# A routed convolution and a linear-attention block on one core: a new order and eight banks at the start, and attention of split operands

## The chip, the cores and the metric

The kernel runs on one core of one Trainium2 chip. The metric is the device time of one execution in microseconds (us), as the median of repeated runs. TensorE is called PE here, VectorE DVE, ScalarE ACT, GpSimd POOL, and SyncE SP; SP issues most DMAs.

## What is computed

Two residual layers over x of shape (32, 256, 28, 28), cut to what matters:

```python
# layer 0: group norm, then a convolution whose weights are mixed for each image out of 8 experts
se    = gn(x).mean(h, w)
gates = sigmoid(se @ route_w.T + route_b)                 # (32, 8)
w_dyn = (gates @ weight.T).reshape(32, 256, 256, 3, 3)
x     = x + conv3x3(gn(x), w_dyn) + bias
# layer 1: group norm, then linear attention and a 5x5 depthwise convolution of v
q, k, v = split(qkv_w @ gn(x) + qkv_b)
q, k  = feature_map(q), feature_map(k)                    # relu, square, normalised over channels
z     = mean_n(k) . q + EPS
attn  = (v k^T / N) q / z
attn  = attn / rms(attn) * norm_w
x     = x + proj_w @ (attn + dwconv5x5(v) + dwc_b) + proj_b
```

## The kernel before

The 256 channels are two halves of 128 partitions. Four stages follow each other, each a block of instructions with a queue for each engine, written out by hand and joined by semaphores. An engine executes its own queue in order, so an instruction that waits holds up all behind it.

**`routed_conv`.** Images are taken in groups of four (`GS`, group number `g`), output channels in two halves `H`. For each group and half the weights of four images are mixed. A *raw* is 128x1024 float32 of expert weights; 36 of them (18, `NCH`, for each `H`) are read once. ACT scales each by 1024 into a float16 high part (`raw_high`), and a low part follows, on DVE for even raws (one instruction, `raw_low`) and on POOL for odd ones (two: a `tensor_scalar` that scales the raw in place, and the subtraction). The pair is stored to DRAM (`store_pair`) for the later groups. High parts are made `LOOK` raws ahead of the mix that uses them; raws live in a ring of six slots (`RING`), but the last raws of `H` = 1 have only two, because the ring lies in space that the mixed weights of `H` = 1 fill. A mix (`mix`, 24 short matmuls) writes one of four PSUM banks `pm`. Three mixes make a triple: of the first two ACT and DVE take high and low parts (`taps_high`, `taps_low`), with the third DVE forms a sum and a difference in PSUM, and ACT and DVE take high and low parts of these (`sums_high`, `sums_low`). The 18 mixes for `g` = 0, `H` = 0 run before the first convolution; those for the next half run between the convolution's matmuls, one after every five units of three matmuls. Ahead of all this stand the statistics of the first four images (`bn_stats` on DVE), their standard deviation (`root`), and the gates. SP loads image and raw by turns at the start.

**`keys_and_values`.** For each image 42 float16 matmuls give keys and values of all pixels (`pk`), and 28 float32 records of PE the product of keys and values (`pv`), which DVE copies out (`product`) and SP stores to `kd`, with the column sum of the keys as column 257.

**`depthwise`.** The 5x5 convolution as matmuls. The change does not touch it.

**`attention`.** One slot of the loop handles image `s` and finishes image `r` = `s` - 1. Pixels are taken in two parts `h` of 448 and 336. In a slot PE does in turn: the mean of squares of `r` (`pz<-aq`), the queries of `s` (24 float16 matmuls, `pa<-hq`), the second half of the projection of `s` - 2 (`pb<-yh`), a turn of the depthwise result (`turned`, four or three transposes into `pd`), `spread` (the scale of each pixel to all partitions, `pb<-sh`), the normaliser (`pz<-tf,kmb`), `attended` for (m, h) = (0,0), (1,0), (0,1), (1,1) (`pa<-tf,vkf`, float32) with turns between, the sum of squares of the queries, and the first half of the projection of `r`. On ACT, `queries` takes the queries out and squares them; on DVE, `project(.., 1)` empties the two banks `pb` that `spread` then writes, `scaled`, `convolved` and `y_low` finish `r`. `attended` in the kernel before is:

```python
products(pe, pa[job[0]][:, 0:HP[h + 1] - HP[h]], [(vk[:, par, c, ch], pixels(tf, c, h)) for c in range(CC)],
         a_full[job[0]])
```

## Time and profile before

| | |
|---|---|
| median of 3 runs | 2523.56 us (2523.28 to 2525.97) |
| the profiled execution's own time | 2527.63 us |
| its span (first to last instruction) | 2525.7 us |
| busy share of the span, PE / DVE / ACT / POOL | 92% / 64% / 60% / 13% |
| mean granted clock of PE | 0.964 |
| convolution, first mix to last matmul | 28.2 to 1122 us |
| keys and values | 1147 to 1638 us |
| depthwise | 1656 to 1880 us |
| attention | 1894 to 2522 us |

A clock of 1.00 is PE's full 2.4 GHz, 0.50 is 1.2 GHz. Matmuls are pipelined: the time that one takes of PE is the distance from its start to the start of the next, not the duration in its row.

### The profile page before, as it was taken

What the parts mean: (1) busy time and instruction counts of PE and PEld (TensorE: products, weight loads), DVE (VectorE), ACT (ScalarE), POOL (GpSimd) and SP (SyncE); (2) the same over time, 40 slices, a digit from 0 to 9 for tenths busy, and PEclk for the clock granted to TensorE, in tenths of its full rate; (3) what the DMA queues carried; (4) which work ended last, traced back from release to release, by engine and by line L of the source; (5) the groups of instructions that cost most, each with busy time, mean ns of one, the idle gap of its engine ahead of it and who ended that gap; (6) DMA issues with size and microseconds to landing.
All of it is one profiled execution on the core that took longest, in us unless ns stands there. A gap on an engine that the chain in (4) does not pass through costs nothing. (4 is left out here: it accounts for less than half of the span.)

```text
span 2525.7 us, 50878 instructions
## 1 busy us (share of the span) xinstructions
PE 2319.1 (92%) x19130; PEld 1538.0 (61%) x19130; DVE 1624.0 (64%) x2945; ACT 1523.9 (60%) x2824; POOL 336.3 (13%) x196
## 2 busy tenths in 40 slices
PE   2579999999999999987999999978879999999998
PEld 2346666666666666644666666678875556555554
DVE  6677777777777777737777777611114666666665
ACT  5756666666666665526777777611116667667664
POOL 5752222222222222200000000000000000000000
PEclk7689999999999999998999999989989999999998
DMA  7748576757575756424665666779965555555553
GB/s 283 262 176 283 206 252 203 252 203 249 206 249 198 245 209 219 163 85 166 200 205 193 197 201 210 283 302 423 424 279 187 198 194 192 192 194 200 189 190 124
DMA packets 195062, 561.36 MB, mean 222 GB/s; under 512 B 13777, under 2 KB 96210, under 8 KB 190674
## 3 DMA queue, kind: packets, MB, share of 16 engines
q1 hardware_dynamic: 185746, 510.89, 56.7%
q0 software_dynamic: 9152, 48.17, 5.3%
q8 instruction: 117, 1.92, 0.3%
q14 instruction: 47, 0.39, 0.1%
HBM read 387.78 MB, written 171.22 MB: 221 GB/s over the span
## 5 line engine op out<-in xcount | busy, mean ns | idle before, releaser
L748 PE MATMUL pc<-xh,wdh 128*128 128x392 f16 x1536 | 510.2, 332 | 12.8 <-issue 6.5
L748 PE MATMUL pc<-xl,wdh 128*128 128x392 f16 x1536 | 510.2, 332 | 0.0
L748 PE MATMUL pc<-xh,wdl 128*128 128x392 f16 x1536 | 509.5, 332 | 0.0
L693 PEld LDWEIGHTS pm<-bg,wr 128*128 128x128 f16 x6456 | 227.4, 99 | 87.8 <-issue 32.9
L693 PE MATMUL pm<-bg,wr 128*128 128x64 f16 x6456 | 237.4, 195 | 44.1 <-DVE pm L538 32.1
L531 DVE SCALAR_TENSOR_TENSOR wdl<-pm,wdh 128x512 f16<-128x512 f32 x192 | 131.8, 688 | 168.8 <-ACT sm L409 93.6
L1214 PE MATMUL pq<-dq,tz 128*128 128x224 f32 x1024 | 206.5, 366 | 35.4 <-issue 18.0
L557 DVE SCALAR_TENSOR_TENSOR xg<-pc,xg 128x392 f32<-128x392 f32 x384 | 204.4, 560 | 52.7 <-PE pc L748 44.0
L1214 PEld LDWEIGHTS pq<-dq,tz 128*128 128x128 f32 x1024 | 202.2, 199 | 39.9 <-issue 19.9
L334 POOL TENSOR_TENSOR xl<-xw,xh 128x1568 f16<-128x1568 f32 x64 | 189.4, 2959 | 213.7 <-ACT xh L451 213.5
L748 PEld LDWEIGHTS pc<-xh,wdl 128*128 128x128 f16 x1536 | 150.9, 98 | 108.6 <-issue 4.8
L748 PEld LDWEIGHTS pc<-xh,wdh 128*128 128x128 f16 x1536 | 151.9, 99 | 105.5 <-issue 11.5
L417 ACT ACTIVATE wdh<-pm 128x512 f16<-128x512 f32 x192 | 104.2, 594 | 182.3 <-DVE pm L538 178.9
L748 PEld LDWEIGHTS pc<-xl,wdh 128*128 128x128 f16 x1536 | 150.4, 98 | 88.0 <-issue 4.1
L791 PE MATMUL pv<-kv 128*128 128x257 f32 x896 | 199.5, 379 | 0.8 <-ACT kv L951 0.8
L791 PE MATMUL pa<-tf,vkf 128*128 128x336 f32 (+1 forms) x512 | 192.8, 500 | 0.0
L791 PEld LDWEIGHTS pv<-kv 128*128 128x128 f32 x896 | 169.2, 189 | 28.7 <-ACT kv L951 1.2
L791 PE MATMUL pk<-wh,hh 128*128 128x512 f16 x448 | 170.8, 381 | 12.7 <-DVE pbc L1079 9.0
L791 PE MATMUL pk<-wl,hh 128*128 128x512 f16 x448 | 170.6, 381 | 0.0
L791 PE MATMUL pk<-wh,hl 128*128 128x512 f16 x448 | 170.5, 381 | 0.0
L1240 DVE COPY ot<-pq 128x448 f32<-128x448 f32 x64 | 40.0, 625 | 202.2 <-PE pq L1214 202.2
L1231 ACT ACTIVATE ot<-pq 128x448 f32<-128x448 f32 x64 | 36.9, 577 | 210.5 <-PE pq L1214 210.5
(160 smaller groups left out, 4233.5 us busy)
## 6 DMA issues: line engine op xcount, KB each, us to landing
wr<-wpair SPq DMA_DIRECT2D x252, 512.0 KB, 4.0
tz<-gd SPq DMA_DIRECT2D x16, 2112.0 KB, 14.1
vd<-dt SPq DMA_DIRECT2D x32, 1024.0 KB, 6.3
dq<-vd SPq DMA_DIRECT2D x8, 4096.0 KB, 29.7
od<-ot SPq DMA_DIRECT2D x8, 3584.0 KB, 20.2
hq<-hd SPq DMA_DIRECT2D x32, 896.0 KB, 4.9
tz<-od SPq DMA_DIRECT2D x32, 896.0 KB, 4.9
x1s<-xg POOLq DMA_DIRECT2D x64, 392.0 KB, 3.7
```

Source lines behind the costliest of these rows:

```text
L334: pool.tensor_tensor(xl[:, i, c, :, 1:1 + IMG, :], xw[:, :, :, :], xh[:, i, c, :, 1:1 + IMG, :], ALU.subtract).then_inc(xl_ok, 1)
L417: act.activation(wdh[:, H, PH * cd + k], pm[bank][:, :].rearrange("p (b m) -> p b m", b=GS), ACT.Copy, scale=0.5 / GSC).then_inc(mix_hi, 1)
L531: dve.scalar_tensor_tensor(wdl[:, H, PH * cd + 3 * pos], pm[bank][:, :].rearrange("p (b m) -> p b m", b=GS), 1.0 / GSC, wdh[:, H, PH * cd ...
L557: last = dve.scalar_tensor_tensor(pixels[:, :, odd], pc[k][:, 0:NT], signs[odd] / WS, pixels[:, :, odd], ALU.mult, ALU.add)
L693: last = pe.matmul(dst, w[:, wk, jb * P:(jb + 1) * P], bg[:, gk].rearrange("p (b j) -> p b j", b=GS), start=(n == 0 and jb == 0), stop=(n ...
L748: last = pe.matmul(pc[k][:, 0:NT], wk[:, H, PH * cd + k, i, :], xk[:, i, c, k, dy:dy + IMG, :], start=(cd == 0 and wk is wdh and xk is xh) ...
L791: last = pe.matmul(bank, w, m, start=(n == 0), stop=(n == len(terms) - 1))
L1214: last = pe.matmul(bank[:, k * B * NB:(k + 1) * B * NB], tz[:, u % TB, ch % TC, P * b:P * b + P], dq[:, q % 2, :, ch % QW, b:b + NB], star ...
L1231: act.activation(*pair(n), ACT.Copy).then_inc(act_free, 1)
L1240: dve.tensor_copy(*pair(n)).then_inc(dve_free, 1)
```

## The change

At the start: SP loads the four images first and the raws behind them. `LOOK` goes from 4 to 5. For an odd raw ACT now scales the raw in place, waits for that, and takes the high part; POOL only subtracts. ACT takes `sums_high` of a triple one step later, and `high` (the float16 copy of a transformed image) a triple later. The first 18 mixes use eight banks, the four `pm` and the four of the convolution, `pc`. In all mixes the bank of the first of a triple is free once its low part is taken, no longer with the sum of the triple.

In attention: the product of keys and values is stored as a rounded part and a remainder, both of type float32r (twice the bytes), and its column sum apart in `km`. ACT makes a float32r high part `th` of the squared queries, DVE the remainder `tl`, and `attended` is three products of float32r for each c. The slot's order changes on PE, ACT and DVE.

```diff
-LOOK = 4
+LOOK = 5
...
+        def bank(g, H, m):
+            if isinstance(g, int) and g == 0 and not H:
+                return (pm + pc)[m % 8]
+            return pm[(NCH * H + m) % 4]
+
+        def freed(g, H, m):
+            return NCH * (2 * g + H) + 3 * (m // 3) + (1, 3, 2)[m % 3]
...
             for i in range(GS):
                 sp.dma_start(xg[:, i], image(i)).then_inc(x0_in[i], 16)
-                load_raw(i)
...
-            for r in range(GS, RING):
+            for r in range(RING):
                 load_raw(r)
...
             def raw_low(r):
                 pool.wait_ge(hi_ok, r + 1)
-                pool.tensor_scalar(raw(r), raw(r), WS, None, ALU.mult).then_inc(lo_step, 1)
-                pool.wait_ge(lo_step, r // 2 + 1)
                 pool.tensor_tensor(pair(r)[:, 1], raw(r), pair(r)[:, 0], ALU.subtract).then_inc(lo_pool, 1)
...
-                act.activation(pair(r)[:, 0], raw(r), ACT.Copy, scale=WS).then_inc(hi_ok, 1)
+                if r % 2:
+                    step(act.activation(raw(r), raw(r), ACT.Copy, scale=WS))
+                act.activation(pair(r)[:, 0], raw(r), ACT.Copy, scale=1.0 if r % 2 else WS).then_inc(hi_ok, 1)
...
-                if i % 2 and i < LOOK:
-                    raw_low(i - 1)
...
             variance(0)
+            raw_low(0)
             scales(0)
+            raw_low(2)
             gates(0)
+            raw_low(4)
...
                 for c in range(CC):
                     dve.wait_ge(v_full[c], s + 1)
-                    last = dve.tensor_copy(vk[:, par, c], pv[c][:, 0:C + 1])
-                    last.then_inc(v_free[c], 1)
+                    step(dve.tensor_copy(vk[:, par, 0, c], pv[c][:, 0:C]))
+                    dve.tensor_tensor(vk[:, par, 1, c], pv[c][:, 0:C], vk[:, par, 0, c], ALU.subtract)
+                    dve.tensor_copy(kv_sum[:, par, c:c + 1], pv[c][:, C:C + 1]).then_inc(v_free[c], 1)
...
+            def queries_high(s, h):
+                act.wait_ge(tf_ok, 4 * s + 2 * h + 1)
+                act.activation(both(th, h), both(tf, h), ACT.Copy).then_inc(tf_ok, 1)
...
                 if live:
                     queries(s, 0)
+                    queries_high(s, 0)
                     queries(s, 1)
+                    queries_high(s, 1)
                     queries_square(s)
+                    attended(s, par, 0)
                 if before:
                     y_high(r, rp, 0)
                 if live:
-                    attended(s, par, 0)
                     root(s)
...
+            def queries_low(s, h):
+                dve.wait_ge(tf_ok, 4 * s + 2 * h + 2)
+                dve.tensor_tensor(both(tl, h), both(tf, h), both(th, h), ALU.subtract).then_inc(tl_ok, 1)
...
-                products(pe, pa[job[0]][:, 0:HP[h + 1] - HP[h]], [(vk[:, par, c, ch], pixels(tf, c, h)) for c in range(CC)],
-                         a_full[job[0]])
+                pe.wait_ge(tl_ok, 2 * s + h + 1)
+                products(pe, pa[job[0]][:, 0:HP[h + 1] - HP[h]], [t for c in range(CC) for t in pairs(
+                    vk[:, par, 0, c, ch], vk[:, par, 1, c, ch], pixels(th, c, h), pixels(tl, c, h))], a_full[job[0]])
```

The order on ACT at the start of the program, before the change (`wr` and `wdl` from `wr` or `wdh` are high parts of raws, `sd` is `root`, `gate` the gates, `wdh<-pm` taps of the first mix):

```order
L398 ACTIVATE wr<-wr 128x1024 x2
L398 ACTIVATE wdl<-wdh 128x1024 x2
L455 ACT_TABLE_LOAD
L455 ACTIVATE sd<-tm 128x8
L459 ACT_TABLE_LOAD
L459 ACTIVATE gate<-pc,hb 128x4
L398 ACTIVATE wdl<-wdh 128x1024
L406 ACTIVATE wdh<-pm 128x512
```

And now:

```order
L414 ACTIVATE wr<-wr 128x1024
L467 ACT_TABLE_LOAD
L467 ACTIVATE sd<-tm 128x8
L413 ACTIVATE wr<-wr 128x1024
L414 ACTIVATE wr<-wr 128x1024
L414 ACTIVATE wdl<-wdh 128x1024
L471 ACT_TABLE_LOAD
L471 ACTIVATE gate<-pc,hb 128x4
L413 ACTIVATE wdh<-wdh 128x1024
L414 ACTIVATE wdl<-wdh 128x1024 x2
L413 ACTIVATE wdh<-wdh 128x1024
L414 ACTIVATE wdl<-wdh 128x1024
```

Before, five high parts stood ahead of the first taps. Now six do, and three in-place scalings (L413) with them; the root stands behind one high part and not behind four.

The order on PE in a slot of attention, from the spread on, before the change:

```order
L1570 MATMUL pb<-sh,sl 128x224 x6
L1570 MATMUL pb<-sh,sl 128x112 x2
L1537 MATMUL pz<-tf,kmb 32x224 x8
L791 MATMUL pa<-tf,vkf 128x448 x2
L1556 MATMUL pd<-idm,tz 128x128 x4
L791 MATMUL pa<-tf,vkf 128x448 x2
L1537 MATMUL pz<-sq,kc 32x224 x8
L1556 MATMUL pd<-idm,tz 128x128 x3
L791 MATMUL pa<-tf,vkf 128x336 x2
```

And now, from the second group of the spread on (`th` and `tl` are the parts of the queries):

```order
L1612 MATMUL pb<-sh,sl 128x112 x2
L807 MATMUL pa<-th,vkf 128x448
L807 MATMUL pa<-tl,vkf 128x448
L807 MATMUL pa<-th,vkf 128x448 x2
L807 MATMUL pa<-tl,vkf 128x448
L807 MATMUL pa<-th,vkf 128x448 x2
L807 MATMUL pa<-tl,vkf 128x448
L807 MATMUL pa<-th,vkf 128x448 x2
L807 MATMUL pa<-tl,vkf 128x448
L807 MATMUL pa<-th,vkf 128x448
L1598 MATMUL pd<-idm,tz 128x128 x4
L1578 MATMUL pz<-tf,kmb 32x224 x8
```

The normaliser moved behind the first two jobs of `attended`, which moved ahead of it and now follow the spread at once.

The order on DVE in the same slot, from the split of the scale to the last convolved part, before the change (`pb` at 336 is `project(.., 1)`, `tz<-tz,col,pb` is `scaled`, `tz<-pd,tz` is `convolved`):

```order
L1440 TENSOR_TENSOR sh<-sf,sh 128x224
L1471 SCALAR_TENSOR_TENSOR tz<-pb,tz 128x336 x2
L1447 SCALAR_TENSOR_TENSOR tz<-tz,col,pb 128x448 x2
L1447 SCALAR_TENSOR_TENSOR tz<-tz,col,pb 128x336 x2
L1456 SCALAR_TENSOR_TENSOR tz<-pd,tz 128x448
L1456 SCALAR_TENSOR_TENSOR tz<-pd,tz 128x448
L1456 SCALAR_TENSOR_TENSOR tz<-pd,tz 128x336
L1460 TENSOR_TENSOR yl<-tz,yh 128x2x448
```

And now:

```order
L1472 TENSOR_TENSOR sh<-sf,sh 128x224
L1505 SCALAR_TENSOR_TENSOR tz<-pb,tz 128x336
L1492 TENSOR_TENSOR tl<-tf,th 128x2x448
L1505 SCALAR_TENSOR_TENSOR tz<-pb,tz 128x336
L1479 SCALAR_TENSOR_TENSOR tz<-tz,col,pb 128x448 x2
L1488 SCALAR_TENSOR_TENSOR tz<-pd,tz 128x448
L1479 SCALAR_TENSOR_TENSOR tz<-tz,col,pb 128x336 x2
L1488 SCALAR_TENSOR_TENSOR tz<-pd,tz 128x448
L1492 TENSOR_TENSOR tl<-tf,th 128x2x336
L1488 SCALAR_TENSOR_TENSOR tz<-pd,tz 128x336
L1496 TENSOR_TENSOR yl<-tz,yh 128x2x448
```

The first remainder `tl` stands between the two instructions that empty the banks of the spread, the second one ahead of the third `convolved`.

## Rows read from the trace of the kernel before

**Rows 1.** Busy time of each engine by stretch, with clock and DMA share

```profile
core 0: us, PE busy (x) PEld busy (x) DVE busy (x) ACT busy (x) POOL busy (x), PEclk, DMA share, GB/s
28.20:94.20 66.00, 23.88 (x432) 22.47 (x432) 43.86 (x60) 46.12 (x68) 46.95 (x18) 0.55 0.69 248
94.20:188.70 94.50, 72.28 (x709) 45.24 (x710) 71.11 (x102) 56.30 (x86) 59.48 (x26) 0.84 0.56 200
1894.20:2502.00 607.80, 603.64 (x4222) 356.98 (x4226) 371.17 (x652) 418.11 (x669) 0.00 (x0) 1.00 0.54 191
```

**Rows 2.** Timeline of the start: us of start, us, engine, line, [idle before]

```profile
16.16 1.97 DVE L617 BATCH_NORM_STATS2 xs<-xg 128x6 f32<-128x392 f32 x4 [1.26 <-DMA xg<-in_x]
19.18 0.71 DVE L622 BATCH_NORM_AGGREGATE st<-xs 128x2 f32<-128x12 f32 x8
28.23 2.72 PE L693 MATMUL pm<-bg,wr 128*128 128x64 f16 x48 [2.04 <-DVE bg L598]
```

**Rows 3.** ACT by line, 28 to 94.2 us: busy, mean ns, idle before

```profile
L398 ACT ACTIVATE wdl<-wdh 128x1024 f16<-128x1024 f32 x9 | 9.5, 1058 | 0.9 <-ACT jk L422 0.9
L417 ACT ACTIVATE wdh<-pm 128x512 f16<-128x512 f32 x10 | 5.4, 594 | 11.0 <-DVE pm L538 11.0
```

**Rows 4.** Timeline, POOL and DVE side by side at 31.8 us

```profile
31.82 2.77 POOL L351 TENSOR_SCALAR wdh<-wdh 128x1024 f32<-128x1024 f32 x1 [7.73 <-ACT wdl L398]
...
33.57 1.23 DVE L523 SCALAR_TENSOR_TENSOR wr<-wr 128x1024 f16<-128x1024 f32 x1
```

**Rows 5.** Waits, 94.2 to 188.7 us: us in total, times, longest

```profile
PE pm L693 <- DVE pm L538: 11.5, 3, 4.2
```

**Rows 6.** Timeline of POOL, 160 to 190 us, three of its rows

```profile
170.59 2.77 POOL L351 TENSOR_SCALAR wr<-wr 128x1024 f32<-128x1024 f32 x1 [7.31 <-ACT wr L398]
173.44 2.14 POOL L353 TENSOR_TENSOR wr<-wr 128x1024 f16<-128x1024 f32 x1
...
182.80 2.77 POOL L351 TENSOR_SCALAR wr<-wr 128x1024 f32<-128x1024 f32 x1 [6.67 <-ACT wr L398]
```

**Rows 7.** The page's costliest groups: the mixes over the whole kernel

```profile
L693 PE MATMUL pm<-bg,wr 128*128 128x64 f16 x6456 | 237.4, 195 | 44.1 <-DVE pm L538 32.1
```

**Rows 8.** Timeline of DVE in keys and values, 1303 to 1314 us

```profile
1303.55 0.69 DVE L987 SCALAR_TENSOR_TENSOR kv<-pk,bkb 128x512 f32<-128x512 f32 x1 [0.24 <-PE pk L791]
...
1313.50 0.42 DVE L1023 COPY vk<-pv 128x257 f32<-128x257 f32 x1 [0.73 <-PE pv L791]
```

**Rows 9.** Timeline of PE in one slot of attention

```profile
2196.41 0.98 PE L1537 MATMUL pz<-aq,kc 128*32 128x224 f32 x16
...
2202.89 0.31 PE L791 MATMUL pb<-yh,wl 128*128 128x336 f16 x1
...
2203.03 0.64 PE L1556 MATMUL pd<-idm,tz 128*128 128x128 f32 x4
2203.50 0.84 PE L1570 MATMUL pb<-sh,sl 128*128 128x224 f16 x8
...
2205.18 1.77 PE L791 MATMUL pa<-tf,vkf 128*128 128x448 f32 x4
2206.93 0.76 PE L1556 MATMUL pd<-idm,tz 128*128 128x128 f32 x4
...
2210.51 1.30 PE L791 MATMUL pa<-tf,vkf 128*128 128x336 f32 x4
...
2211.64 0.52 PE L1556 MATMUL pd<-idm,tz 128*128 128x128 f32 x3
...
2215.49 0.98 PE L1537 MATMUL pz<-aq,kc 128*32 128x224 f32 x16
```

**Rows 10.** Timeline of ACT and DVE in the same slot

```profile
2200.54 1.04 ACT L1357 ACTIVATE tf<-tf,col 128x896 f32<-128x896 f32 x1
...
2202.38 0.51 DVE L1471 SCALAR_TENSOR_TENSOR tz<-pb,tz 128x336 f32<-128x336 f32 x1 [1.71 <-PE pb L791]
...
2211.13 1.08 DVE L1460 TENSOR_TENSOR yl<-tz,yh 128x896 f16<-128x896 f32 x1
...
2214.27 0.76 ACT L1383 ACTIVATE aq<-tz 128x672 f32<-128x672 f32 x1
```

More of the change, by code:

```diff
@@ L237, in job, with had_bank, by_image @@
             return PH * (2 * GS * g + GS * H + i)
-        def place(g, H, m):
-            n = NCH * H + m
-            return n % 4, 2 * NCH // 4 * g + n // 4
+        def bank(g, H, m):
[4 more added lines that the diff above has]
+            return NCH * (2 * g + H) + 3 * (m // 3) + (1, 3, 2)[m % 3]
+        def had_bank(g, H, m):
+            n = NCH * H + m
+            if isinstance(g, int) and g == 0 and n < NCH + 4:
+                last = m - 8 if n < NCH else [k for k in range(NCH) if k % 8 == n % 4][-1]
+                return (0, 0, last) if last >= 0 else None
+            return (g, H, m - 4) if m >= 4 else (g, 0, NCH + m - 4) if H else (g - 1, 1, NCH + m - 4)
+        def by_image(tile):
+            return tile[:, :].rearrange("p (b m) -> p b m", b=GS)
         def group(g, H, cd):
@@ L282, in load_w @@
             def load_w(g, H, m):
-                slot, times = place(g, H, m)
+                slot = (NCH * H + m) % 4
                 if isinstance(g, int) and g == 1 and not H and m < 4:
@@ L405, in taps_high @@
                     act.wait_ge(p_out[cd], 16 * SLOT.count(cd))
-                last = act.activation(wdh[:, H, PH * cd + 3 * pos], pm[bank][:, :].rearrange("p (b m) -> p b m", b=GS),
-                                      ACT.Copy, scale=1.0 / GSC)
+                last = act.activation(wdh[:, H, PH * cd + 3 * pos], by_image(bank(g, H, m)), ACT.Copy, scale=1.0 / GSC)
                 if pos == 0:
-                    last = act.activation(sm[:, :], pm[bank][:, :], ACT.Copy)
+                    need(act, sum_ok, group(g, H, cd))
+                    last = act.activation(sm[:, :], bank(g, H, m)[:, :], ACT.Copy)
                 last.then_inc(mix_hi, 1)
             def sums_high(g, H, cd):
-                first, times = place(g, H, 3 * cd)
-                act.wait_ge(m_free[first], times + 1)
+                act.wait_ge(sum_ok, group(g, H, cd) + 1)
                 for k, m in ((1, 3 * cd + 2), (2, 3 * cd + 1)):
-                    bank, _ = place(g, H, m)
-                    act.activation(wdh[:, H, PH * cd + k], pm[bank][:, :].rearrange("p (b m) -> p b m", b=GS),
-                                   ACT.Copy, scale=0.5 / GSC).then_inc(mix_hi, 1)
+                    act.activation(wdh[:, H, PH * cd + k], by_image(bank(g, H, m)), ACT.Copy, scale=0.5 / GSC).then_inc(mix_hi, 1)
             def moments(dst, src, sync):
@@ L459, in gates @@
                 act.activation(gate[:, :], pgate, ACT.Tanh, scale=0.5, bias=hb[:, :]).then_inc(gate_ok, 1)
-            for r in range(LOOK):
+            raw_high(0)
+            root(0)
+            for r in (1, 2):
                 raw_high(r)
-            root(0)
             gates(0)
+            for r in range(3, LOOK):
+                raw_high(r)
             for m in range(NCH):
@@ L677, in mix @@
             def mix(g, H, m):
-                slot, times = place(g, H, m)
                 if isinstance(g, int) and g == 0:
@@ L682, in mix @@
                 else:
-                    pe.wait_ge(w_in[slot], 16 * (times - 2 * NCH // 4 + 1))
-                    w = wr[:, slot]
+                    n = NCH * H + m
+                    pe.wait_ge(w_in[n % 4], 16 * (2 * NCH // 4 * (g - 1) + n // 4 + 1))
+                    w = wr[:, n % 4]
                 if m == 0 and H == 0:
                     pe.wait_ge(bg_ok, g + 1)
-                k, times = place(g, H, m)
-                need(pe, m_free[k], times)
-                bank = pm[k][:, :].rearrange("p (b m) -> p b m", b=GS)
+                if had_bank(g, H, m):
+                    pe.wait_ge(m_free, freed(*had_bank(g, H, m)))
+                out = by_image(bank(g, H, m))
                 for jb in range(8):
-                    dst = bank[:, :, jb * JB:(jb + 1) * JB]
+                    dst = out[:, :, jb * JB:(jb + 1) * JB]
                     for n, (wk, gk) in enumerate(((0, 0), (0, 1), (1, 0))):
@@ L715, in weights @@
             def weights(g, H, k):
-                if k in (0, 3):
-                    pe.wait_ge(mix_lo, 2 * group(g, H, CC * 3 - 1) + (2 if k else 1))
-                else:
-                    bank, times = place(g, H, NCH - k)
-                    pe.wait_ge(m_free[bank], times + 1)
+                if k == 3:
+                    pe.wait_ge(mix_lo, group(g, H, CC * 3))
+                else:
+                    pe.wait_ge(m_free, freed(g, H, NCH - (k or 3)))
             def phase(g, H):
@@ L733, in phase @@
                                 weights(g, H, k)
+                            if isinstance(g, int) and g == 0 and not H and not i and not k:
+                                pe.wait_ge(m_free, freed(0, 0, NCH - 3))
                             pe.wait_ge(conv_out, job(g, H, i) + k + 1)
@@ L1240, in _, with attention @@
                 dve.tensor_copy(*pair(n)).then_inc(dve_free, 1)
-def attention(nc, x1s, hd, kd, od, out, col, wh, wl, kc, idm, pbc, tz, od_out):
+def attention(nc, x1s, hd, kd, km, od, out, col, wh, wl, kc, idm, pbc, tz, od_out):
     ov = out.rearrange("b (c p) h w -> b p c (h w)", c=CC)
@@ L1492, in slot @@
                 if not (isinstance(s, int) and s < 2):
-                    project(s - 2, par, 1)
+                    project(s - 2, par, 1, (0,))
+                if live:
+                    queries_low(s, 0)
+                if not (isinstance(s, int) and s < 2):
+                    project(s - 2, par, 1, (1,))
                 if before:
                     scaled(r, rp, 0)
+                    convolved(r, rp, 0, 0)
                     scaled(r, rp, 1)
-                    convolved(r, rp, 0, 0)
                     convolved(r, rp, 1, 0)
+                if live:
+                    queries_low(s, 1)
+                if before:
                     convolved(r, rp, 0, 1)
@@ L1609, in slot @@
                 if live:
-                    attended(s, par, 1, 0)
+                    pe.wait_ge(tf_ok, 4 * s + 3)
+                    need(pe, ms_free, s)
+                    quarters(0, lambda c: kmb[:, c], tf, kz_full)
                     pe.wait_ge(tsq_ok, s + 1)
```

90 lines of the change are left out of this document (46 added, 44 removed).

## The prediction

> **What bounds the kernel now.** I read the profile by stage, as the shares of busy time mix stages with different limits. The stretches [rows 1] show three different things. From the first mix to the first convolution (66.0 us) PE is busy for 23.9 us at half clock; ACT, DVE and POOL are busy for 44 to 47 us each and none is full, so a chain of waits between them sets the pace. In the first half of group 0 (94.5 us) PE is busy for 72.3 us at a clock of 0.84 and still waits for mixes. In attention PE is busy for 603.6 of 607.8 us at full clock, so PE's own work is the bound, and ACT (69%) and DVE (61%) have room. The timeline of one slot of attention [rows 9] then shows what that work is: a slot lasts 2215.49 - 2196.41 = 19.08 us.
>
> **Attention, PE's work.** One job of `attended` on 336 pixels takes 2211.64 - 2210.51 = 1.13 us and one on 448 pixels 1.75 us [rows 9]. A float16 matmul of 336 columns takes 2203.03 - 2202.89 = 0.14 us in the same rows, which is one pass at one column a cycle; so 448 columns take 0.187 us. The float32 job of 336 pixels is 8 such passes (two c, four each). By passes a job of 448 is 1.50 us; the second of the two stands between that and 1.75. The four jobs are thus 1.13 x 2 + 1.50 + 1.75, 5.5 us, and up to 5.8; I take 5.6. After the change they are 24 float32r matmuls. No row shows that type. Its lower bound is the float16 pass: 12 x 0.187 + 12 x 0.14 = 3.9 us, which saves 1.7. Its upper bound is float32's own four passes for each matmul, 24 x 4 passes, 15.8 us, which costs 10. Between them stands the load of the weights, which are of four bytes now: the nearest row is the turn, four single-pass matmuls of 128 columns with float32 weights in 2203.50 - 2203.03 = 0.47 us, 0.12 us each with load and all. That is less than 0.14, so the loads stay hidden, and I take one pass: 1.65 us less a slot, 17.43 in place of 19.08.
>
> The Trainium skill (FP8 and Floating Point Precision, TensorE Precision Notes) says the same of float32, four passes, and has the reduced form read four bytes and truncate them. The rule that speaks against the change is in its page TensorE: Matmul & The Clock Gate (Weight-path perf modes, and LDWEIGHTS): the fast weight load is not for 4-byte weights, and a plain load takes the columns over 1.2 GHz, 107 ns for 128. By it the sum stays the same, since 107 ns is under a matmul of 140; it would bite only if loads of this type took longer than a matmul.
>
> **Attention, what the new order waits for.** I laid the durations of the rows along the new order, in us from the start of a slot. ACT has squared the first part at 2200.54 + 1.04, that is 5.2 [rows 10]; the high part costs about 1.0 (as long as that square), so `th` is there at 6.2. DVE has emptied the first bank at 2202.38 + 0.51, that is 6.5; the remainder costs 1.08, as the subtraction of 896 elements in [rows 10], so `tl` is there at 7.6, and only then comes the second bank: 8.1. PE reaches the spread at 7.1 [rows 9]. Its first half writes the first bank, to 7.5; the second half must wait for the second bank until 8.1. That is a new stall of about 0.6 us in each slot, and `attended` right behind it waits for nothing more. Further on: both jobs are done at 10.8, the squares of the result at 12.3 on ACT, `y_high` of the first part at 13.3; DVE fits the second remainder in at 12.9, `y_low` at 15.3, the last `convolved` at 15.7; behind it `y_high` of the second part at 16.5, the last two results out at 17.3 and their square (0.76, [rows 10]) at about 18.05. (All are instructions of 0.4 to 1.1 us like those in [rows 10].) PE's next slot begins with this square. Before, it ended at 2214.27 + 0.76, 0.46 us ahead of need. Now PE's work with its stall ends at 17.43 + 0.6 = 18.03 and the square comes at 18.05: the two limits meet at **18.1 us a slot**. Over the 31 slots that hold both images that is 31 x 0.98 = **30 us less**. With no stall it would be 31 x 1.65 = 51; with ACT's and DVE's chain 0.5 us longer, 15.
>
> **Keys and values.** DVE does two steps more for each c (a subtraction of 256 columns and a copy of one, with a wait between), about 0.6 us each, 1.2 us an image. The cover is the four banks ahead: DVE catches up with PE in each image and waits for it for 0.24 us [rows 8], and the second copy waits 0.73 us for the product, so part of the first c's cost falls into a wait. I cost it at nothing; without that cover it would be at most 1.2 x 32 = 38 us. The extra store of `km` on SP and the doubled `kd` stand in a stretch with the DMA engines under two thirds busy: nothing.
>
> **The start.** The last statistics of image 3 start at 16.16 us, when its data come, and the aggregate at 19.18, behind a `raw_low` [rows 2]. Three raws (1.6 of 4.8 MB) no longer stand ahead of image 3, so both come 4 to 5 us earlier. One `raw_low` (1.23 us, [rows 4]) now stands in front of the scales. The first mix, at 28.23, comes at about 24. But its taps on ACT stand behind one more high part and three scalings of 1.06 us [rows 3]: I count **2 us**. Then the 66 us up to the first convolution: ACT waited 11.0 us for the sums [rows 3], which now come a step later, and other waits fall to the eight banks. On the other side it gets some seven in-place scalings of 1.06 us and their waits, 8 us. Its 46.1 us [rows 1] become 54; with 6 or 7 of waits left it is 61: **5 us less**.
>
> **First half of group 0.** PE waited 11.5 us for the sum (L538) to free a bank [rows 5]; that bank is now free before. But DVE is busy for 71 of 94.5 us there and nearly all the time in the first part, so I count half, 5. Near the end each odd raw takes a full turn of its slot: 182.80 - 170.59 = 12.2 us from one POOL scaling to the next [rows 6]. The 2.77 us of POOL go and 1.06 of ACT with a wait come: 1.7 us less for each of three turns, 5. Together **10 us**. In the later groups the mixes' waits for that sum (32.1 us in the whole kernel, [rows 7]) are mostly those above; the second bank of a triple frees where it did: **3 us**.
>
> What POOL's scaling did to DVE is a place where page and row differ. DVE's `raw_low`, which reads two SBUF tensors, ran 1.23 us in the middle of a POOL `tensor_scalar` [rows 4], its usual time: no blocking, so I count nothing for it. The Trainium skill (SBUF — State Buffer, shared port pair) has a GpSimd operation that reads SBUF block such a DVE operation for the whole of its length. By it the start would gain some 4 us more.
>
> **Sum.** 30 + 2 + 5 + 10 + 3 = 50 us. The profiled execution took 2527.63 us itself, 4.1 above the median; 50 less is 2477.6 for it, and **2474 us** for the median. What a measurement of this kernel can tell from no change is about 0.2%, 5 us.
>
> **Rivals.**
> - *PE alone sets attention.* If the second bank is emptied in time, or the high part is quicker, slots take 17.43 us: 51 + 20, 2453 us. For it: ACT and DVE have a third of room [rows 1]. Against it: three instructions stand in front of that bank. Chance 0.17.
> - *The gain is mostly lost to waits or to loads.* If a load of float32r weights takes longer than the matmul that should hide it, or ACT's chain is 0.5 us longer, attention gives 15 or less; with the start at 20 that is 2489, with a start at 10, 2499. Against it: 0.12 us in the turn. Chance 0.22.
> - *POOL's lock.* The removed scalings free DVE at the start, 4 us more: 2470. [rows 4] speak against it. Chance 0.06.
> - *Slower: float32r in more than one pass.* Attended breaks even when a float32r matmul takes 5.6/24 = 0.23 us in the mean; at two passes (0.33) a slot costs 7.9 - 5.6 = 2.3 us more plus the stall: 31 x 2.9 = 90 us, less 20, 2594 us. At four passes it is over 2800. No row excludes it; chance 0.04.
>
> The forecast itself, attention at 23 to 38 us and the rest at 12 to 26, has 0.51; its own range is 2460 to 2489. For the 8 in 10 it must reach into the first two rivals: 2450 to 2498. Faster by over 0.2%: 0.94; within: 0.02; slower: 0.04.
>
> **What the profile after would show.** A float32r matmul every 0.14 and 0.19 us, with no gap for loads. In each slot of attention a wait of PE of about 0.6 us inside the spread, for DVE's emptying of `pb`, and a slot of 18.1 us. A small or no wait at the first square of the next slot. Keys and values with an unchanged period. The first mix near 24 us, the first convolution near 87, and no mix that waits for the sum; on POOL turns of 10.5 us in place of 12.2 at the end of the ring. The prediction is wrong if the float32r rate is not one pass, if DVE falls behind in keys and values, or if ACT with its added scalings paces the first 100 us without a gain.

## The result, and the profile after

The changed kernel takes 2486.99 us (median of 4 runs, 2486.07 to 2488.52), the kernel before 2523.47 (2523.28 to 2525.97): a ratio of 0.9854 with a 95% interval of 0.9838 to 0.9869, 36.5 us less. The forecast was 2474, in a range of 2450 to 2498. The profiled execution after took 2486.07 us, 0.9 under its median, where that of before was 4.2 over its own; so the two traces differ by 41.2 us of span (2525.7 and 2484.5), against 50 forecast for traces.

The same three stretches as in [rows 1], now in the trace of after (columns as there):

```profile
24.20:93.60 69.40, 20.35 (x433) 19.16 (x434) 50.39 (x61) 54.86 (x78) 28.25 (x12) 0.66 0.74 268
93.60:178.80 85.20, 66.79 (x686) 42.17 (x687) 61.70 (x97) 63.71 (x92) 34.45 (x16) 0.89 0.60 217
1885.40:2477.00 591.60, 572.34 (x4527) 404.08 (x4528) 435.59 (x733) 471.78 (x736) 0.00 (x0) 0.99 0.61 211
```

The first stretch has grown, from 66.0 to 69.4 us; the forecast had it at 61. The second fell from 94.5 to 85.2. The timeline of the start beside [rows 2]:

```profile
14.30 0.71 DVE L634 BATCH_NORM_AGGREGATE st<-xs 128x2 f32<-128x12 f32 x8
...
24.21 2.72 PE L708 MATMUL pm<-bg,wr 128*128 128x64 f16 x48 [3.67 <-DVE bg L612]
...
26.76 0.58 ACT L421 ACTIVATE wdh<-pm 128x512 f16<-128x512 f32 x1
```

The aggregate comes 4.9 us earlier and the first mix 4.0. Where the other time went, read as positions in the two traces (first matmul of each stage):

| | before | after | difference |
|---|---|---|---|
| first convolution | 94.24 | 93.57 | -0.7 |
| first `pk` of keys and values | 1146.59 | 1131.72 | -14.9 |
| first depthwise `pq` | 1655.78 | 1646.63 | -9.2 |
| first `pa` of attention | 1894.20 | 1885.42 | -8.8 |
| end of the span | 2525.7 | 2484.5 | -41.2 |

These positions come from one execution of each kernel, and they scatter: in the six traces that have the changed convolution as it is (after and five of the runs below) the first `pk` starts between 1131.4 and 1136.3 us. After is at the early end of that.

Three things stand in the table: nearly nothing is won up to the first convolution, 5.7 us are lost between the first `pk` and the depthwise stage, and attention with the end gives 32.4.

One slot of attention on PE, the counterpart of [rows 9]:

```profile
2190.76 0.98 PE L1578 MATMUL pz<-aq,kc 128*32 128x224 f32 x16
...
2197.85 0.55 PE L1612 MATMUL pb<-sh,sl 128*128 128x224 f16 x4
2198.70 0.47 PE L1612 MATMUL pb<-sh,sl 128*128 128x224 f16 x4 [0.30 <-DVE tz L1505]
2198.98 0.45 PE L807 MATMUL pa<-th,vkf 128*128 128x448 f32 x1
2199.27 0.37 PE L807 MATMUL pa<-tl,vkf 128*128 128x448 f32 x1
2199.48 0.58 PE L807 MATMUL pa<-th,vkf 128*128 128x448 f32 x2
2199.89 0.37 PE L807 MATMUL pa<-tl,vkf 128*128 128x448 f32 x1
...
2208.86 0.98 PE L1578 MATMUL pz<-aq,kc 128*32 128x224 f32 x16
```

The slot is 2208.86 - 2190.76 = 18.10 us, and its wait stands where it was forecast, in the middle of the spread: between its two halves lie 0.85 us, 0.38 without a wait (four of the eight matmuls, half of the 0.77 us of [rows 9]), so 0.47. The three matmuls from 2199.27 to 2199.89 take 0.62 us: 0.207 each. DVE and ACT in the same slot:

```profile
2196.72 0.51 DVE L1505 SCALAR_TENSOR_TENSOR tz<-pb,tz 128x336 f32<-128x336 f32 x1 [1.39 <-PE pb L807]
2197.15 1.08 DVE L1492 TENSOR_TENSOR tl<-tf,th 128x896 fp32r<-128x896 f32 x1
2198.15 0.50 DVE L1505 SCALAR_TENSOR_TENSOR tz<-pb,tz 128x336 f32<-128x336 f32 x1
```

```profile
2207.96 0.76 ACT L1413 ACTIVATE aq<-tz 128x672 f32<-128x672 f32 x1
```

The second bank is emptied behind `tl`, at 2198.65, and PE goes on at 2198.70. The last square ends at 2208.72, 0.14 us ahead of its use.

What held the first 70 us shows in the waits of PE and of SP, 20 to 94 and 24 to 94 us (total, times, longest):

```profile
PE pm L708 <- POOL wdl L367: 29.8, 3, 14.1
PE pc L708 <- POOL wdl L367: 7.7, 1, 7.7
PE pc L764 <- DVE wdl L546: 7.5, 1, 7.5
```

```profile
SPq L316 <- ACTq L435: 37.9, 4, 11.0
```

PE waits for POOL's remainders, L367 (`raw_low` of the odd raws). SP stands at its staging loads (L316), each of which waits for ACT's work on the one before. POOL's own timeline:

```profile
48.99 2.96 POOL L350 TENSOR_TENSOR xl<-xw,xh 128x1568 f16<-128x1568 f32 x1 [9.90 <-ACT xh L463]
51.90 2.12 POOL L367 TENSOR_TENSOR wdl<-wdh,wdl 128x1024 f16<-128x1024 f32 x1
53.98 2.46 POOL L367 TENSOR_TENSOR wr<-wr 128x1024 f16<-128x1024 f32 x1
...
79.46 2.96 POOL L350 TENSOR_TENSOR xl<-xw,xh 128x1568 f16<-128x1568 f32 x1 [11.90 <-ACT xh L463]
```

POOL is not busy, it stands: the subtraction for `xl` waits 9.9 and 11.9 us for ACT's `high`, with remainders behind it that PE wants. The change moved `high` a triple later in ACT's list and left `low` where it was in POOL's.

### The profile page after: what moved, and what is told of

Its sections match the earlier page's. It is cut to its first block and busy times, and to the rows that moved or that the text cites. A ratio compares the mean times of both kernels' runs of the same rounds, so it can differ in the third digit from the quotient of the medians.

```text
span 2484.5 us, 52134 instructions
## 1 busy us (share of the span) xinstructions
PE 2263.7 (91%) x19386; PEld 1572.6 (63%) x19386; DVE 1701.6 (68%) x3137; ACT 1591.9 (64%) x2906; POOL 283.9 (11%) x178
## 5 line engine op out<-in xcount | busy, mean ns | idle before, releaser
L764 PE MATMUL pc<-xh,wdh 128*128 128x392 f16 x1536 | 508.4, 331 | 30.5 <-DVE mt L588 10.5
L708 PE MATMUL pm<-bg,wr 128*128 128x64 f16 x6360 | 231.1, 194 | 19.4 <-DVE wdl L559 14.4
L1235 PE MATMUL pq<-dq,tz 128*128 128x224 f32 x1024 | 204.9, 364 | 42.1 <-DMA dq<-vd 22.2
L764 PEld LDWEIGHTS pc<-xh,wdh 128*128 128x128 f16 x1536 | 151.2, 98 | 122.5 <-issue 18.8
L1252 ACT ACTIVATE ot<-pq 128x448 f32<-128x448 f32 x64 | 36.9, 576 | 215.7 <-PE pq L1235 215.7
L807 PE MATMUL pa<-th,vkf 128*128 128x336 f32 (+1 forms) x512 | 156.3, 358 | 3.5 <-DVE tl L1492 3.5
```

What stands on the lines that cost most here:

```text
L708: last = pe.matmul(dst, w[:, wk, jb * P:(jb + 1) * P], bg[:, gk].rearrange("p (b j) -> p b j", b=GS), start=(n == 0 and jb == 0), stop=(n ...
L764: last = pe.matmul(pc[k][:, 0:NT], wk[:, H, PH * cd + k, i, :], xk[:, i, c, k, dy:dy + IMG, :], start=(cd == 0 and wk is wdh and xk is xh) ...
L807: last = pe.matmul(bank, w, m, start=(n == 0), stop=(n == len(terms) - 1))
L1235: last = pe.matmul(bank[:, k * B * NB:(k + 1) * B * NB], tz[:, u % TB, ch % TC, P * b:P * b + P], dq[:, q % 2, :, ch % QW, b:b + NB], star ...
L1252: act.activation(*pair(n), ACT.Copy).then_inc(act_free, 1)
```

## Experiments

In each, the median of up to five runs is set against runs of the kernel before on the same chip. "Over after" compares the ratios: after has 0.9854.

**The two halves apart.** `routed_conv` of before (with `LOOK = 4`) in the changed kernel, and the other way round.

> The convolution is that of before (its first loads, four mixing banks, look-ahead 4); keys and values, depthwise and attention are those of the changed kernel. From the two traces attention gives 32.4 us, and 5.7 us are lost between the last matmul of keys and values and the first of the depthwise stage. If the two parts don't touch each other: first mix again at 28.2 us, slot of attention 18.10 us, 2523.5 - 26.7 = about 2497 us. Rival (the store of km, with its small packets, is late only because the convolution left the queues in another state): nothing is lost before the depthwise stage, 2491 us.

> The routed convolution is that of the changed kernel (images first, eight banks in group 0, ACT scales the odd raws, look-ahead 5); everything behind it is that of before. If the parts add: first pk matmul at about 1132 us, attention at 19.08 us a slot, 2523.5 - 14.5 = about 2509 us. If some of the convolution's gain were due to chance between two profiled executions (the execution of before was 4.1 us above its median): 2513 us.

Measured: attention alone is 2500.28 us against 2525.94 (ratio 0.9898, 0.9883 to 0.9913), the convolution alone 2512.74 (0.9955, 0.9941 to 0.9969). That is 25.7 and 13.2 us, 38.9 together, where the whole change gives 0.0146 x 2525.9 = 36.9. The parts add within the intervals. The second expectation had 14.5 us of gain if what the traces show is all real, and 10.5 if part of it is chance between two executions. The ratio gives 11.4, with an interval from 7.8 to 14.9, and doesn't decide between them. In the trace of attention alone the first `pk` matmul starts at 1144.74 and the first `pq` at 1661.17, 516.4 us apart; in that of the convolution alone 509.9, as before (509.2). So the 5.7 us (7.2 in this trace) belong to the new keys and values and not to the state that the convolution leaves behind; the rival of the first expectation falls.

**The two orders of the start.** In POOL's list, and in SP's:

```diff
-                if m >= 4 and m % 3 == 2 and m // 3 - 1 < 2 * CC:
-                    low(0, *divmod(m // 3 - 1, CC))
+                if m >= 7 and m % 3 == 1 and m // 3 - 2 < 2 * CC:
+                    low(0, *divmod(m // 3 - 2, CC))
...
+FIRST_STORE = (4, 11, 14, 16, 17)
-                if r in FIRST_LOAD:
-                    load_half(-1, 1, FIRST_LOAD.index(r))
+                if r in FIRST_STORE:
+                    load_half(-1, 1, FIRST_STORE.index(r))
```

> The changed kernel with two orders altered while the images of group 0 are mixed: POOL's subtraction for xl moves a triple later, to where ACT's high part now stands (behind the odd remainders of the raws), and SP's staging loads stand behind the stores of pairs 4, 11, 14, 16, 17 instead of 4, 7, 9, 11, 13. Theory (queue order: odd remainders and raws are late because POOL and SP stand blocked at ACT's later instructions): the 66 us from first mix to first convolution come back and part of the forecast's 5 more, first convolution at 86 to 89 us instead of 93.6, total 2480 to 2483 us. Rival (ACT's added scalings, 8 us of work, pace the stretch): first convolution stays at 93 to 94, 2487 us, and PE's waits move from POOL to ACT.

> The changed kernel with only POOL's subtraction for xl moved to where ACT's high part stands; SP's staging loads stay where they are. Both moves together gave 84.9 instead of 93.6 us for the first convolution. If POOL's place alone did it: 85 to 87 us, and ACT still waits some 12 us for raws. If the late raws did it, SP being blocked: 91 to 93 us.

> The changed kernel with only SP's staging loads moved behind later stores; POOL's subtraction for xl stays where it is. POOL's move alone left the first convolution at 92.4 us, both moves gave 84.9. If SP's blocked queue alone was the cause: 85 to 87 us, ratio 0.982. If the raws are needed early and POOL must be free to use them (both locks in a row): 90 to 93 us, ratio 0.985.

Measured, with the first convolution in the trace:

| POOL's `low` | SP's staging | first convolution | ratio (95%) |
|---|---|---|---|
| as changed | as changed | 93.57 | 0.9854 (0.9838 to 0.9869) |
| moved | as changed | 92.42 | 0.9853 (0.984 to 0.9867) |
| as changed | moved | 91.69 | 0.9854 (0.9839 to 0.9869) |
| moved | moved | 84.93 | 0.9816 (0.9803 to 0.983) |

Either move alone gives nothing that can be told: after and the five runs that leave this part alone have the first convolution at 92.1 to 93.8 us. Both moves give 8.6 us there, at least 7.2 against the earliest of these, and 0.38% of the time. They are two locks in a row, and the waits show that they are. With POOL's alone, PE's waits for POOL halve (all three kinds together from 39.3 to 19.7 us, the largest kind from 29.8 to 9.9). But SP still stands, ACT waits for raws as in after (11.6 us in all, and 12.8), and the wait moves to the end, in front of the first convolution:

```profile
PE pc L764 <- DVE wdl L546: 18.3, 1, 18.3
PE pm L708 <- POOL wdl L367: 9.9, 3, 3.6
```

```profile
ACT wdl L414 <- DMA wdh<-in_wmix: 7.6, 3, 4.9
```

With SP's alone, ACT doesn't wait for a raw any more. But PE waits for POOL as long as in after (39.5 us in all), and now SP does too:

```profile
PE pm L709 <- POOL wdl L368: 23.6, 3, 11.9
PE pc L709 <- POOL wdl L368: 13.5, 1, 13.5
```

```profile
SPq L296 <- POOL wdl L368: 36.1, 5, 12.3
```

With both, the stretch from the first mix to the first convolution is 60.9 us, what the prediction had (61), and ACT is busy for 56.1 of them. So the rival, that ACT's scalings pace the stretch, was wrong for the changed kernel and names what comes next.

**Who scales the odd raws.** POOL again, two operations a raw; ACT one:

```diff
+                pool.tensor_scalar(raw(r), raw(r), WS, None, ALU.mult).then_inc(lo_step, 1)
+                pool.wait_ge(lo_step, r // 2 + 1)
...
-                if r % 2:
-                    step(act.activation(raw(r), raw(r), ACT.Copy, scale=WS))
```

> The changed kernel with POOL scaling the odd raws again, in two operations a raw, and ACT doing one operation for each raw. Theory (the start is paced by the order on POOL and SP): POOL's queue, already the one that PE waits for, gets 10 scalings of about 2.8 us more; first convolution later, at 97 to 102 us instead of 93.6, 4 to 12 us slower than the changed kernel. Rival (ACT's scalings pace the start): ACT loses 8 us of work before the first convolution, which comes at 86 to 90 us, 4 to 7 us faster than the changed kernel.

Measured: 2507.83 us, ratio 0.9934 (0.9921 to 0.9948), 20 us slower than after. The first convolution comes at 95.31, 1.7 us later, where the theory had 97 to 102 and the rival 86 to 90. Of the 1.7 us 1.55 stand before the first mix already (25.76 and 24.21); from there to the first convolution it is 69.5 us here and 69.4 in after. So POOL's scalings cost next to nothing in that stretch, and ACT, freed of as many, gains nothing. The rival falls, and the theory's mechanism isn't seen either. The copy of the moments in group 1 (L620) comes at 262.87 instead of 255.84. So 7.0 of the 20 us are the start and group 0. The other 13.7 come in groups 1 to 6, between the first and the last such copy, where the code is the same. Both stretches, of after and of this kernel (columns as in [rows 1]):

```profile
255.84:1110.30 854.46, 828.07 (x9528) 548.83 (x9526) 631.95 (x1209) 524.15 (x904) 199.22 (x132) 1.00 0.62 210
```

```profile
262.87:1131.00 868.13, 834.47 (x9521) 552.39 (x9518) 632.05 (x1210) 524.36 (x904) 199.39 (x132) 0.99 0.60 207
```

PE stands 7.3 us longer and is busy 6.4 us longer, for the same matmuls at a lower granted clock. Two rows of ACT and one of PE show where it stands:

```profile
510.44 1.05 ACT L458 ACTIVATE xf<-xg,nb,rs 128x784 f32<-128x784 f32 x1 [2.92 <-issue]
...
515.43 0.60 ACT L421 ACTIVATE wdh<-pm 128x512 f16<-128x512 f32 x1 [2.12 <-issue]
...
530.00 1.46 PE L708 MATMUL pm<-bg,wr 128*128 128x64 f16 x24 [5.36 <-DVE wdl L559]
```

ACT sits idle and waits for nothing that the profile shows, 13.4 us in five places from 180 to 1110 us (in after: none). PE then waits for the taps behind it, once for 5.4 us, and its granted clock, 1.00 before that wait, is 0.75 in the 10 us behind it. The queue of instruction loads beside it, of after and of this kernel (packets, MB, share):

```profile
q14 instruction: 49, 0.40, 0.1%
```

```profile
q14 instruction: 68, 0.56, 0.1%
```

The edit took 18 activations out of ACT's list ahead of that loop. That ACT's code then has to be loaded again in the loop fits both views. But the number of activations alone can't be the reason: the kernel before lacks the same 18, and it has 47 packets and no such idle time. No run tried it by itself, so the cause of ACT's idle time stays open.

**Both banks emptied first.** DVE adds both projections ahead of `tl`:

```diff
                 if not (isinstance(s, int) and s < 2):
-                    project(s - 2, par, 1, (0,))
+                    project(s - 2, par, 1)
                 if live:
                     queries_low(s, 0)
-                if not (isinstance(s, int) and s < 2):
-                    project(s - 2, par, 1, (1,))
```

> The changed kernel, but DVE adds both projections of the second part of image s-2 (empties both pb banks) ahead of the remainder tl, instead of one before and one behind it. Theory (the 0.47 us wait inside the spread is the second bank, standing behind tl): that wait goes, a smaller one of 0.1 to 0.2 us comes at the first attended, whose tl is 0.5 us later; slot about 17.8 us, 31 x 0.3 = 9 us less, about 2478. Rival (the ring of ACT and DVE that ends in the square aq sets 18.05 us whatever the spread waits for): slot 18.05 to 18.1, 2487 us, with PE waiting at the next slot's first square instead.

Measured: 2508.43 us, ratio 0.9933 (0.9919 to 0.9947): 20 us slower, where both theories had faster or the same. I had counted DVE's instructions but not that the second addition itself waits for PE:

```profile
2228.53 0.51 DVE L1505 SCALAR_TENSOR_TENSOR tz<-pb,tz 128x336 f32<-128x336 f32 x1 [1.40 <-PE pb L807]
2229.38 0.51 DVE L1505 SCALAR_TENSOR_TENSOR tz<-pb,tz 128x336 f32<-128x336 f32 x1 [0.35 <-PE pb L807]
2230.26 1.09 DVE L1492 TENSOR_TENSOR tl<-tf,th 128x896 fp32r<-128x896 f32 x1 [0.37 <-DVE tz L1505]
```

```profile
2231.50 0.44 PE L807 MATMUL pa<-th,vkf 128*128 128x448 f32 x1 [1.00 <-DVE tl L1492]
```

`tl` starts 1.73 us behind the start of the first addition, not 0.43. From the start of the spread to the first attended matmul it is now 1.84 us (2229.66 to 2231.50), in after 1.13 (2197.85 to 2198.98), and the slot is 18.80 us: the wait moved to `attended` and grew by 0.7. In the changed kernel `tl` fills the time in which DVE would wait for PE.

**The projection between the halves of the queries.** What is wanted is that PE has the banks full earlier. The diff of the last experiment, and on PE:

```diff
                 if live:
-                    queries(s, par, half)
+                    queries(s, par, half, 0)
                 if not (isinstance(s, int) and s < 2):
                     project(s - 2, 1)
+                if live:
+                    queries(s, par, half, 1)
```

> The changed kernel, with two orders of attention altered: PE projects the second part of image s-2 between the two halves of the queries instead of behind both, and DVE adds both of these projections before the remainder tl. The run before (both additions ahead of tl, PE's order kept) moved the wait to attended and made it longer, 1.0 us, as tl came behind an addition that itself waited for PE. Here both additions are over by 5.8 us after the slot's start, before the high part is there (6.2), so tl is there at 7.3 as now, and the spread (7.1 to 7.8) waits for nothing. Theory (the slot of 18.10 is PE's work, 17.6, plus that wait of 0.47, and the final square follows PE's times): slot 17.65 us, 31 x 0.45 = 14 us less than the changed kernel, ratio about 0.980. Rival (ACT's and DVE's ring sets 18.05 by itself, as the prediction had it): the slot stays at 18.05 and PE waits 0.4 to 0.5 us at the first square of the next slot; ratio 0.985 as for the changed kernel.

Measured: 2473.19 us, ratio 0.9793 (0.978 to 0.9806), 15 us less than after. In its trace:

```profile
2185.62 0.98 PE L1579 MATMUL pz<-aq,kc 128*32 128x224 f32 x16
...
2192.72 0.84 PE L1613 MATMUL pb<-sh,sl 128*128 128x224 f16 x8
2193.37 0.45 PE L807 MATMUL pa<-th,vkf 128*128 128x448 f32 x1
...
2203.22 0.98 PE L1579 MATMUL pz<-aq,kc 128*32 128x224 f32 x16
```

```profile
2202.32 0.76 ACT L1413 ACTIVATE aq<-tz 128x672 f32<-128x672 f32 x1
```

The eight matmuls of the spread are one row without a wait, the slot is 17.60 us, and the final square, 17.96 us behind the slot's start in after, ends 17.46 behind it here: it followed PE, and the theory holds. At 17.6 us a slot the ring of ACT and DVE was no limit of its own.

**The old order of PE in attention.** The normaliser ahead of the attended jobs, float32r kept:

```diff
+                    quarters(0, lambda c: kmb[:, c], tf, kz_full)
                     attended(s, par, 0, 0)
-                    attended(s, par, 1, 0)
                 if before:
                     turned(r, rp, rh, 1, 0)
...
+                    attended(s, par, 1, 0)
-                    quarters(0, lambda c: kmb[:, c], tf, kz_full)
```

> The changed kernel with PE's order in attention as before: the quarters of the normaliser kz stand ahead of the first attended job again, and the turn of the first part stands between the two attended jobs. The wait in the spread stands ahead of all of it and stays. Theory (PE's own work and that wait set the slot; the order behind it matters only through ACT and DVE, which have room): attended ends 0.8 us later, ACT's high part of the result comes at 10.9 instead of 10.1 us after the slot's own start of the attended work, DVE takes it up 0 to 0.1 us later, slot 18.1 to 18.2 us, 0 to 3 us in all. Rival (the reordering is what keeps the ring of ACT and DVE off the path): slot 18.5 to 18.9 us, 12 to 25 us more.

Measured: 2509.76 us, ratio 0.9945 (0.9931 to 0.9958), 23 us over after; the rival holds. The slot is 18.8 us and the ring is now the limit:

```profile
2227.17 0.76 ACT L1413 ACTIVATE aq<-tz 128x672 f32<-128x672 f32 x1
```

```profile
2217.11 0.46 PE L1612 MATMUL pb<-sh,sl 128*128 128x224 f16 x4 [0.30 <-DVE tz L1505]
...
2227.99 0.99 PE L1578 MATMUL pz<-aq,kc 128*32 128x224 f32 x16 [0.23 <-ACT aq L1413]
```

From the second half of the spread to the next slot it is 2227.99 - 2217.11 = 10.88 us, in after 2208.86 - 2198.70 = 10.16. Of the 0.72, 0.23 lie in the groups that changed places (4.42 against 4.19 us for the same work, in the gaps where PE goes from one kind of matmul to another), and about 0.5 in waits of the last two groups, for `yl` and for the square `aq`. I had seen room in the busy shares; the room isn't there along the chain from `attended` through ACT, DVE and PE's projection to the last square.

**The two sums in kd's row.** `kd` gets two more columns, and `km` with its 64 transfers goes:

```diff
-                sp.dma_start(k.rearrange("p a c n -> p (a c n)"), vk[:, par].rearrange("p a c n -> p (a c n)").bitcast(F32)).then_inc(vk_out[par], 16)
-                sp.dma_start(m, kv_sum[:, par]).then_inc(vk_out[par], 16)
+                sp.dma_start(k, vkw[:, par].bitcast(F32)).then_inc(vk_out[par], 16)
```

> The changed kernel, but the two sums of an image are written as the last two columns of its row of kd and leave and come with it: the 32 stores and 32 loads of km, 128 rows of 8 bytes each, are gone. Theory (5.7 us were lost between keys and values and the depthwise stage, as the stage's first load waits for stores that end later, the small one last): from the last pv matmul to the first depthwise matmul 18 to 19 us instead of 22.5, 3 to 4.7 us less in all, ratio 0.984. Rival (the doubled kd row is what ends late, or the load itself is slower): no difference, ratio 0.9854.

Measured: PE's wait for the first `dq`, after and here:

```profile
PE pq L1235 <- DMA dq<-vd: 22.2, 1, 22.2
```

```profile
PE pq L1232 <- DMA dq<-vd: 18.4, 1, 18.4
```

That is 3.8 us, as the theory had it, and before had 17.4. The other traces agree: the nine with `km` have 22.2 to 24.3 us there, the four without it 17.4 to 19.6. The median, 2484.95 us with a ratio of 0.9844 (0.9831 to 0.9857), is 0.10% under after, less than the interval: the wait is shown, the gain in the whole isn't told apart. In after SP issues that load 7.3 us behind the last `km` (1633.19 and 1625.88), before 3.5 behind the last `kd` and here 4.2. What SP stands for in those 7.3 us is first a large store, the last `vd<-dt`, for 5.0 us, and then the last `km`, for 0.7. That large store lands 11.1 us behind its issue in after, 4.4 in before and 5.2 here. So the small stores are shown to cost these 3.8 us, but not only by their own latency: a large store beside them is late as well. Why it is late isn't shown.

**All that helped, together.** Both orders of the start, the projection between the queries, the sums in kd's row.

> The changed kernel with the three edits that helped by themselves: both queue orders of the start (first convolution at 84.9 us), PE's projection between the halves of the queries with both additions ahead of tl (slot 17.60 us), and the sums in kd's row (4 us less before the depthwise stage). If they add: the gains against before, measured in ratios, were 0.9816, 0.9793 and 0.9844 where the changed kernel alone has 0.9854; so 0.9854 - 0.0038 - 0.0061 - 0.0010 = 0.9745, about 2460 us. Rival (an earlier start is given back, as in the run with both orders, where 8.6 us at the first convolution were 3.8 at the first matmul of keys and values in the profiled execution): 0.977, 2466 us.

Measured: 2459.3 us (2458.23 to 2463.19) against 2523.05, ratio 0.9745 (0.9731 to 0.9758). It beats both kernels, by 63.8 and about 27 us, and the gains add as expected; the 0.977 of the rival, by which part of the earlier start is given back, lies outside the interval. In its trace the first convolution is at 84.53 us, the wait for `dq` 19.6 and a slot 17.62.

## Why the prediction was right, and where not

The total is inside the range and 13 us above the value. The largest term was right, one at the start and one behind keys and values missed. In the traces 8.8 of the forecast 50 us are missing: 6.3 at the first convolution and 5.7 before the depthwise stage, less 3.2 in the other stages, which together gave more than their terms. The medians show 4.7 us less gain than the spans of the two traces, as one profiled execution lay above its median and the other below. Term by term, as traces show them:

- **Attention, 30 us forecast, 32.4 measured; slot 18.1 and 18.10.** The chain of the argument held at the place that mattered: `tl` ahead of the second addition, the second bank late, a wait of PE inside the spread (0.6 forecast, 0.47 seen). That the slot came out to the hundredth is partly luck: the work was forecast 0.17 us too short and the wait 0.13 too long. Two parts of the chain were off. *PE's work*: I had 17.43 us, and the run that takes the wait away shows 17.60. The four attended jobs take 4.56 us there, not 3.9, since the float32r matmul comes every 0.207 and 0.157 us and not every 0.187 and 0.14; but the groups around them, which followed float32 jobs before, lose 0.44 us of gaps (the turns of 0.59, 0.47 and 0.35 us are 0.57, 0.39 and 0.27, the first normaliser 0.78 instead of 0.91, and the step out of the spread 0.65 instead of 0.77). *The second limit*: "the last square at 18.05, the two limits meet" was wrong. The square comes when PE lets it; once the wait was gone it came at 17.46. A chain laid out from the slot's start with PE's old times in it gives back those times.
- **Float32r in one pass** held. The loads of four-byte weights cost at most the 0.017 us by which a matmul is slower than float16; what these are wasn't tried.
- **The first mix, -4 us, and the first taps, -2: measured -4.0 and -2.9** (29.70 and 26.76).
- **Up to the first convolution, -5: this is the step that failed.** I had ACT's 46.1 us become 54 (measured 54.86) and took "6 or 7 of waits left" without laying POOL's and SP's lists beside ACT's. The waits left were 14.5 us. The failing place is POOL's `low`, which the diff doesn't touch: its partner `high` was moved a triple later, so it stands longer and holds the remainders behind it. The other is SP, which the diff doesn't touch there either: it must hand out raws five ahead of their use and stands at the staging loads. Both together cost 8.6 us; the runs showed that neither alone does.
- **Group 0 and later, -10 and -3: measured -14.2** from the first convolution to the first `pk` (-14.9 against -0.7); in the other five traces with this convolution the same stretch is 9.1 to 13.7 us shorter than in before. POOL's turns at the end of the ring are 10.5 and 9.6 us (its subtractions start at 156.32, 166.84 and 176.43), 10.5 forecast. The mixes' idle time over the whole kernel fell from 44.1 [rows 7] to 19.4 us, and what is left waits for the second remainder:

```profile
L708 PE MATMUL pm<-bg,wr 128*128 128x64 f16 x6360 | 231.1, 194 | 19.4 <-DVE wdl L559 14.4
```

- **Keys and values, nothing.** Right inside the stage: the first `pk` and the last `pv` keep their distance within 1.0 us. Wrong at its end: I had put the extra store of `km` at nothing because the DMA engines have room. Of the 5.7 us 4.8 are the longer wait for the first `dq`, and taking `km` out gave 3.8 of them back. The room in the mean didn't help the last stores, for whose ends the stage waits.
- **"PE alone sets attention" (2453)** is what the projection between the queries brings (2473 with the start as it is, 15 us less than after): the mechanism was real, but the bank was late, as said against it.
- **POOL's lock.** I argued from [rows 4] that POOL's scaling doesn't block DVE, and costed its removal at nothing. The trace of the kernel with that scaling put back agrees, and the one of after shows what does block. Here, POOL's scaling is under way when DVE's remainder starts, and DVE takes its 1.22 us:

```profile
18.34 2.80 POOL L367 TENSOR_SCALAR wr<-wr 128x1024 f32<-128x1024 f32 x1 [17.65 <-ACT wr L414]
...
20.14 1.22 DVE L539 SCALAR_TENSOR_TENSOR wdl<-wdh,wdl 128x1024 f16<-128x1024 f32 x1
```

And in after, beside POOL's subtraction:

```profile
19.40 2.12 POOL L367 TENSOR_TENSOR wr<-wr 128x1024 f16<-128x1024 f32 x1 [18.70 <-ACT wr L414]
...
20.29 2.31 DVE L539 SCALAR_TENSOR_TENSOR wdl<-wdh,wdl 128x1024 f16<-128x1024 f32 x1 [0.81 <-ACT wdl L414]
```

DVE takes 2.31 us and not 1.22. It ends at 22.60, 1.08 us behind POOL's end at 21.52, as if it had begun in earnest only then. The Trainium skill (SBUF — State Buffer, shared port pair) has a DVE operation with two SBUF inputs and a GpSimd operation that reads SBUF exclude each other, the first to start holding the pair for its whole length. The trace agrees for POOL's `tensor_tensor`; for its `tensor_scalar` the 1.22 us speak against it, and the measurement decides. The same lock shows where POOL's two remainders run behind a late `xl`: DVE's four subtractions, 1.99 us at 70.03, take 5.74 us here and 5.73 at 82.56:

```profile
52.08 5.74 DVE L583 TENSOR_TENSOR xw<-xf 128x392 f32<-128x392 f32 x4 [1.27 <-POOL xl L350]
```

## What to carry to other kernels

When a change moves an instruction on one engine, lay beside it the lists of the engines that wait for it, untouched ones and the queue of SP too, and look at what stands behind each waiting instruction: here two such places held some 8 us, and mending one of them gave nothing. An instruction that fills a wait is in the right place even when it delays its neighbour: find out whether that neighbour has its data before moving it ahead. A small store that costs nothing in a loop can cost time where a stage ends with waiting for all its stores; here it was 3.8 us.

## What the runs showed of the hardware

- A float32r matmul of 448 columns comes every 0.207 us and one of 336 every 0.157, about 0.017 us more than float16 (0.189 and 0.142 in the same slot). Writing float32r took 1.08 us on DVE for 896 elements, as long as the subtraction `yl` to float16 of the same size [rows 10].
- With POOL scaling the odd raws, ACT stood idle in its later loop for 13.4 us with nothing to wait for, beside 68 instead of 49 packets of instruction loads. The cause is open; the kernel before, with as few activations, had 47 packets and no such idle time.
- Around a wait of PE of 5.4 us in that run the granted clock was 1.00 before and 0.75 over the next 10 us. Over the six groups PE was busy 6.4 us longer for the same matmuls, at a mean clock of 0.99 and not 1.00.
- Beside the small stores of `km` the last large store of keys and values landed 11.1 to 12.3 us behind its issue (three traces), without them 4.4 to 5.4 (four).
- POOL's `tensor_tensor` holds up a DVE instruction with two SBUF inputs until it ends (2.31 instead of 1.22 us), POOL's `tensor_scalar` didn't (1.22 us beside it).
